# A selective scan with a mixture of experts behind it, on one core: w_down in halves, softplus three steps apart, the x load and the x1 store at other steps, and x + D xn of two chunks by TensorE

## The chip, the core and the metric

The kernel runs on one core of a Trainium2 chip. A core has five engines with a queue of instructions each: TensorE (PE in the profile, PEld for its weight loads), VectorE (DVE), ScalarE (ACT), GpSimd (POOL) and SyncE (SP), which here only issues DMAs. They meet at semaphores. The metric is the device time of one execution in microseconds (us), and less is better. All data are fp32.

## The reference

The input x has 4096 tokens of 512 channels. Two residual layers follow each other:

```python
x = x + selective_scan(layernorm(x), ...)      # D_STATE = 16, DT_RANK = 128
x = x + moe(layernorm(x), ...)                 # 8 experts, top 2, H = 512

def selective_scan(u, delta, A, B, C, D):      # delta = softplus(u Wx Wdt + bias)
    # dA = exp(delta * A), dBu = (delta * u) * B, for each channel and state
    h = dA_t * h + dBu_t
    y_t = sum over the 16 states of h * C_t
    return y + u * D

# moe: rms norm, router logits, top 2 of 8, the tokens sorted by expert,
# (gelu(x Wgate) * (x Wup)) Wdown for each, weighted and added back to its token
```

With xn the normalized x, the first layer's output is x1 = x + D xn + y. The part x + D xn is called the base below.

## The kernel before

**Chunks and steps.** The tokens are cut into NC = 8 chunks of CH = 512. One chunk of the scan is UNITS = 64 steps, 4 channel blocks k for each of 16 states n, 512 steps in all. In step st ScalarE makes the decay (L725, exp, into one of two PSUM banks), GpSimd makes dbu = du * B (L569, up to 8 steps ahead, BR), VectorE runs the scan (L881), TensorE transposes h back to tokens (L1126, two banks), and VectorE adds h * C into x1 (L897). In chunks 0 and 1 and in a part of chunk 2 ScalarE and TensorE take over half of these additions (L739, L1136).

**What else is hung on the steps.** Each engine's program is one loop over the steps, with tables that say at which step s of 64 a piece of other work stands. The prologue prepares the next chunk c: statistics of x (DV_ST = 12), the norm (AC_XN = 22), transposes to u (PE_U), the low-rank projections, softplus (softplus_1 and softplus_2 on ScalarE from AC_Z, then time_step L573 and times_u L577 on GpSimd from GP_DELTA), and the base on GpSimd: skip (L587, D xn) and residual (L591, + x) from GP_BASE = 42, one of them per step. The epilogue handles the chunk just scanned: the x1 store to `out` (sp_x1), norm, routing, and scattering its rows sorted by expert from GpSimd (L553, step 35 on). softplus_1 of block k waits until time_step of block k - 2 has read zabs, which has two buffers.

**Experts.** 71 tiles of 128 sorted rows. A tile is four gate and four up pieces (L1190), the transposes of the next tile's rows (L1178), and four products with w_down (L1202) for the tile before. A planner deals the pieces out over the steps, by room(s), a table of how many TensorE passes a step has free beside VectorE's work; 41 tiles are done within the scan and the others behind it. The weights of a tile come by two DMAs, w_gu (2 MB, two buffers) and w_down (1 MB; one buffer up to tile 36, two after). The product of tile g into PSUM and gelu (L774 to L780, with a table load on either side) run on ScalarE between the decays.

**What sets the order of the DMAs.** SyncE has one queue. In step order it issues the B rows for step st + 12 (brep, four steps at a time, L459), the x load (step SP_XIN = 2 of the chunk), the x1 store (step 7), sorted rows and w_gu and w_down at the steps of the planner. Each waits for its buffer: w_gu of tile g for the up product of tile g - 2, w_down for the down product before it. Whatever stands behind a waiting DMA waits too. GpSimd issues the scatter of rows and the additions into `out` (L598) itself.

**x1 has two buffers.** skip of chunk c writes the buffer of chunk c - 2, and for c >= 2 waits until that chunk's store has landed (`gp.wait_ge(S["x1_stored"], c * 16)`).

## Time and profile before

| | |
|---|---|
| median of 3 runs | 1496.84 us (1488.23 to 1497.01) |
| the profiled execution | 1494.94 us |
| its span, first to last instruction | 1493.2 us |
| TensorE clock granted, mean over the span | 0.958 |
| TensorE, VectorE, ScalarE, GpSimd busy | 1316.1, 1069.6, 873.1, 1015.3 us |
| DMA | 333.00 MB, mean 223 GB/s |
| dbu on GpSimd, x512, mean | 1434 ns |
| scan on VectorE, x512, mean | 1272 ns |
| down product, 128x512, x432, mean | 617 ns |

Busy time is the union of an engine's instructions. The idle time before an instruction is put down to the engine or DMA whose semaphore came last; "issue" means that the profile shows no such engine. The busy time of L587 or L569 can be drawn longer than the distance to the next instruction, so for a queue without gaps I read distances between starts.

### The profile page before, as it was taken

To read this page: it belongs to the slowest core of one execution; us is meant where nothing else is said; L and a number is where in the kernel's file an instruction comes from. 1 tells how busy PE (TensorE), PEld (TensorE's weight loads), DVE (VectorE), ACT (ScalarE), POOL (GpSimd) and SP (SyncE) were. 2 spreads that over 40 slices of the span, in tenths; PEclk is the share of its full clock that TensorE was granted. 3 is DMA by queue.
4 is the path that set the end of the run, shared out by engine and by line. 5 is a ranking of instruction groups with operands and counts; after the bars stand their busy time and mean duration, and the time that the engine had idled before them with its cause. 6 is when DMAs were issued, how large, how long until landed. Compare 5 with 4: busy or idle time off the path is not lost. (4 is left out here: it accounts for less than half of the span.)

```text
span 1493.2 us, 24974 instructions
## 1 busy us (share of the span) xinstructions
PE 1316.1 (88%) x8222; PEld 977.7 (65%) x8222; DVE 1069.6 (72%) x1545; ACT 873.1 (58%) x1367; POOL 1015.3 (68%) x904
## 2 busy tenths in 40 slices
PE   4687786568989998999899989998979989999996
PEld 2344443336777677767776777676757778888874
DVE  2998997999989999999899989997999200000000
ACT  4677666645765676567656765675555433434432
POOL 4999979969966998699769976997683521111111
PEclk9798899888999999999999999999999999999998
DMA  3112220334697869786978697768786899999994
GB/s 108 49 32 72 71 86 30 99 145 154 211 295 228 256 222 302 246 257 220 322 226 257 217 305 243 254 219 273 251 285 204 285 354 348 338 330 338 327 337 127
DMA packets 152337, 333.00 MB, mean 223 GB/s; under 512 B 31312, under 2 KB 31824, under 8 KB 152208
## 3 DMA queue, kind: packets, MB, share of 16 engines
q1 hardware_dynamic: 136144, 293.31, 57.4%
q0 software_dynamic: 16064, 38.09, 11.1%
q8 instruction: 66, 1.08, 0.3%
q14 instruction: 63, 0.52, 0.1%
HBM read 284.36 MB, written 47.00 MB: 222 GB/s over the span
## 5 line engine op out<-in xcount | busy, mean ns | idle before, releaser
L569 POOL TENSOR_TENSOR dbu<-du,brep 128x512 f32<-128x512 f32 x512 | 674.5, 1434 | 97.6 <-DVE h L881 81.9
L881 DVE TENSOR_TENSOR_SCAN h<-bank,state,dbu 128x512 f32<-128x512 f32 x512 | 647.3, 1272 | 37.5 <-ACT bank L725 31.0
L1190 PEld LDWEIGHTS bank<-xT,w_gu 128*128 128x128 f32 x4544 | 532.6, 192 | 48.8 <-issue 48.8
L725 ACT ACTIVATE bank<-delta,a_neg 128x512 f32<-128x512 f32 x512 | 352.5, 690 | 340.1 <-DVE h L881 337.9
L1190 PE MATMUL bank<-xT,w_gu 128*128 128x128 f32 x4544 | 548.7, 276 | 0.4 <-issue 0.4
L1126 PEld LDWEIGHTS bank<-ident,h 128*128 128x128 f32 x2048 | 248.1, 147 | 256.6 <-DVE x L897 82.8
L1126 PE MATMUL bank<-ident,h 128*128 128x128 f32 x2048 | 330.4, 287 | 95.9 <-DVE x L897 70.4
L897 DVE SCALAR_TENSOR_TENSOR x<-bank,ct,x 128x512 f32<-128x512 f32 x440 | 320.1, 728 | 34.0 <-PE bank L1126 33.7
L598 POOL DMA_INDIRECT out<-ysb,aux x71 | 112.3, 1582 | 286.2 <-ACT ysb L786 223.9
L993 DVE TENSOR_TENSOR act<-act,bank 128x512 f32<-128x512 f32 x71 | 48.5, 683 | 287.1 <-PE bank L1190 287.1
L1202 PE MATMUL bank<-w_down,act 128*128 128x512 f32 x432 | 216.4, 617 | 26.3 <-issue 24.7
L1202 PEld LDWEIGHTS bank<-w_down,act 128*128 128x128 f32 x432 | 74.3, 196 | 78.6 <-issue 76.6
L786 ACT ACTIVATE ysb<-bank,aux 128x512 f32<-128x512 f32 x71 | 48.4, 682 | 116.2 <-PE bank L1202 116.2
L774 ACT ACT_TABLE_LOAD x71 | 91.1, 1283 | 1.3
L780 ACT ACT_TABLE_LOAD x71 | 91.1, 1283 | 1.2
L553 POOL DMA_INDIRECT sorted_rows<-rows,slot x64 | 64.3, 1005 | 37.9 <-DVE slot L950 27.6
L1136 PE MATMUL bank<-xt,ident 128*128 128x512 f32 x144 | 86.0, 683 | 0.0
L771 ACT COPY xT<-bank 128x512 f32<-128x512 f32 x71 | 41.3, 581 | 58.9 <-PE bank L1178 58.9
L778 ACT ACTIVATE act<-bank 128x512 f32<-128x512 f32 x71 | 42.4, 597 | 48.0 <-PE bank L1190 47.5
L1202 PE MATMUL bank<-delta,act 128*128 128x512 f32 x136 | 63.7, 606 | 3.6 <-issue 3.6
L1178 PE MATMUL bank<-ident,xt 128*128 128x128 f32 x284 | 43.8, 277 | 9.6 <-ACT act L778 6.6
L739 ACT ACTIVATE xt<-bank,ct 128x512 f32<-128x512 f32 x72 | 48.4, 673 | 5.1 <-PE bank L1126 5.1
(136 smaller groups left out, 924.8 us busy)
## 6 DMA issues: line engine op xcount, KB each, us to landing
w_gu<-expert_weights SPq DMA_DIRECT2D x71, 2048.0 KB, 9.6
w_down<-expert_weights SPq DMA_DIRECT2D x54, 1024.0 KB, 8.8
brep<-b_rows SPq DMA_DIRECT2D x127, 256.0 KB, 5.3
xt<-sorted_rows SPq DMA_DIRECT2D x71, 256.0 KB, 7.5
delta<-expert_weights SPq DMA_DIRECT2D x17, 1024.0 KB, 9.8
x_in<-x SPq DMA_DIRECT2D x8, 1024.0 KB, 7.9
out<-x SPq DMA_DIRECT2D x8, 1024.0 KB, 12.1
aux<-sorted_rows SPq DMA_DIRECT2D x142, 0.5 KB, 6.2
```

The source lines that it names most:

```text
L553: gp.indirect_dma_start(out=sorted_rows, out_offset=bass.IndirectOffsetOnAxis(ap=slot[:, k // TOP_K, k % TOP_K:k % TOP_K + 1], axis=0), in ...
L569: gp.tensor_tensor(dbu[:, st % BR], du[:, c % 2, k], brep[:, m % BRR], ALU.mult).then_inc(S["dbu_ready"], 1)
L598: gp.indirect_dma_start(out=out, out_offset=bass.IndirectOffsetOnAxis(ap=aux[:, g % AUXR, 0:1].bitcast(I32), axis=0), in_=ysb[:, g % 2], i ...
L725: nc.scalar.activation(da[st % DAR][:], delta[:, c % 2, k], ACT.Exp, scale=a_neg[:, k, n:n + 1])\
L774: nc.scalar.preload_act_table_set("gelu_apprx_tanh_and_others")
L780: nc.scalar.preload_act_table_set("natural_log_exp_and_others")
L881: V.tensor_tensor_scan(h[:, m % HG, k], da[st % DAR][:], dbu[:, st % BR], state[:, n, k:k + 1], ALU.mult, ALU.add).then_inc(S["scan_done"], 1)
L897: V.scalar_tensor_tensor(x1[:, c % 2, t], hT[q % HTR][:], ct[:, c % 2, t, n:n + 1], x1[:, c % 2, t], ALU.mult, ALU.add).then_inc(S["acc_do ...
L1126: last = nc.tensor.transpose(hT[q % HTR][:, k * P:(k + 1) * P], h[:, m % HG, k, t * P:(t + 1) * P], ident[:])
L1136: last = nc.tensor.matmul(ring_bank("y", c, t)[:], ident[:], xt[:, t], start=n == 0, stop=n == states(c) - 1)
L1190: last = nc.tensor.matmul(ring_bank(what, g)[:, j * P:(j + 1) * P], w_gu[:, g % 2, k, half * H + j * P:half * H + (j + 1) * P], xT[:, g % ...
L1202: last = nc.tensor.matmul(ring_bank("o", g)[:], act[:, g % 2, k, :], down_w[b][:, k, :], start=k == 0, stop=k == KB - 1)
```

## The change

Four edits. First, w_down is loaded by two DMAs of two k blocks each, each with its own semaphore; the first half may be asked for once the first two of the four down products before it are done (`down_half`). Second, softplus of the four blocks stands 3 steps apart instead of 2, and begins 3 steps earlier. Third, x of the next chunk but one is asked for at step 54 (the load for chunk 1 ahead of the loop), and x1 is stored at step 33 instead of 7. Fourth, the base of chunks 1 and 2 is made by TensorE: ident times x_in and u times a diagonal matrix of D into one PSUM bank, copied to x1 by ScalarE. The diagonal lies in w_gu's second buffer until the weights of tile 1 are loaded.

```diff
-        EPI = dict(dv_st=3, sp_x1=7, gp_r=14, ac_n=12, gp_rms=15, gp_tag=16, pe_x2=14, ac_x2=15, pe_lgT=19,
+        EPI = dict(dv_st=3, sp_x1=33, gp_r=14, ac_n=12, gp_rms=15, gp_tag=16, pe_x2=14, ac_x2=15, pe_lgT=19,
...
-        SP_XIN, DV_ST, GP_R, AC_XN, PE_U, AC_U = 2, 12, 24, 22, 29, 30
+        SP_XIN, DV_ST, GP_R, AC_XN, PE_U, AC_U = 54, 12, 24, 22, 29, 30
...
-        PE_Z, AC_Z, GP_DELTA, GP_BASE = 47, 48, 57, 42
+        PE_Z, AC_Z, GP_DELTA, GP_BASE = 44, 45, 54, 42
...
+        PE_BASED, PE_BASE, AC_BASE = 2, 56, 57
...
+        down_at = {}
+        for g in range(TILES):
+            for half in range(2):
+                if g == 0:
+                    asked = FIRST_SLOT
+                elif g <= TWO:
+                    asked = piece_step[g, DOWN + KB // 2 * (half + 1) - 1] + 1
+                else:
+                    asked = piece_step[g - 1, PIECES - 1] + 2
+                down_at.setdefault(asked, []).append((g, half))
...
             def load_x(c):
-                wait(sp, "base_ready", c * TB)
+                if c >= 1:
+                    for t in range(TB):
+                        base_made(sp, c - 1, t)
...
+                    before = g - 1 if g <= TWO else g - 2
+                    if half:
+                        full(sp, "o", before)
+                    else:
+                        sp.wait_ge(S["down_half"], before + 1)
...
+            load_x(1)
...
-                    if s == SP_XIN:
-                        load_x(c)
+                    if s == SP_XIN and c < LAST:
+                        load_x(c + 1)
...
-                    if s in range(GP_BASE, GP_BASE + 2 * TB, 2):
+                    if s in range(GP_BASE, GP_BASE + 2 * TB, 2) and c > PE_BASED:
...
+            def copy_base(c, t):
+
+                full(ac, "base", c, t)
+                if t == 0 and c >= 2:
+                    ac.wait_ge(S["x1_stored"], c * 16)
+                nc.scalar.copy(x1[:, c % 2, t], ring_bank("base", c, t)[:]).then_inc(free("base", c, t), 1)
...
+            def base(c, t):
+
+                to = begin("base", c, t)
+                nc.tensor.matmul(to[:], ident[:], x_in[:, t], start=True, stop=False)
+                for k in range(KB):
+                    last = nc.tensor.matmul(to[:, k * P:(k + 1) * P], u[:, k, t * P:(t + 1) * P], d_diag[:, k], start=False,
+                                            stop=k == KB - 1)
+                ended(last, "base", c, t)
```

Three places show how the order of instructions moves. SyncE's queue before, steps 2 to 7 of chunk 4 (x_in is the x load, out<-x the x1 store, brep the B rows):

```order
L420 DMA x_in<-x 128x4x512
...
L477 DMA w_down<-expert_weights 128x4x512
L459 DMA brep<-b_rows 128x512
...
L466 DMA w_gu<-expert_weights 128x4x1024
L449 DMA out<-x 128x4x512
```

The same queue in the changed kernel, steps 30 to 34 of chunk 4 (L512 is a half of w_down, L495 w_gu, L476 the store):

```order
L512 DMA w_down<-expert_weights 128x2x512
L486 DMA brep<-b_rows 128x512
...
L495 DMA w_gu<-expert_weights 128x4x1024
L476 DMA out<-x 128x4x512
...
L512 DMA w_down<-expert_weights 128x2x512
L486 DMA brep<-b_rows 128x512
```

The store has gone from behind the w_gu of step 6 to behind the w_gu of step 32, and the x load has left the place ahead of w_down.

ScalarE's queue before, steps 52 to 54 of chunk 4, from softplus_1 of k = 2 (L708 to L713) to softplus_1 of k = 3; L725 is the decay, L717 softplus_2, L774 to L780 the gelu of a tile:

```order
L708 ACTIVATE zabs<-bank,bdt 128x512
L710 ACTIVATE delta<-bank,bdt 128x512
L713 ACTIVATE zabs<-zabs 128x512
L725 ACTIVATE bank<-delta,a_neg 128x512
L774 ACT_TABLE_LOAD
L778 ACTIVATE act<-bank 128x512
L780 ACT_TABLE_LOAD
L717 ACTIVATE zabs<-zabs 128x512
L725 ACTIVATE bank<-delta,a_neg 128x512
L708 ACTIVATE zabs<-bank,bdt 128x512
```

The same in the changed kernel, steps 51 to 54 (L752 to L757 softplus_1, L761 softplus_2, L769 the decay, L818 to L824 the gelu):

```order
L752 ACTIVATE zabs<-bank,bdt 128x512
L754 ACTIVATE delta<-bank,bdt 128x512
L757 ACTIVATE zabs<-zabs 128x512
L769 ACTIVATE bank<-delta,a_neg 128x512
L761 ACTIVATE zabs<-zabs 128x512
L769 ACTIVATE bank<-delta,a_neg 128x512
L818 ACT_TABLE_LOAD
L822 ACTIVATE act<-bank 128x512
L824 ACT_TABLE_LOAD
L769 ACTIVATE bank<-delta,a_neg 128x512
L752 ACTIVATE zabs<-bank,bdt 128x512
```

The gelu keeps its step; softplus_2 has left the gap between two decays in which the gelu stands.

GpSimd's queue before, from step 42 of chunk 0 on (L587 and L591 are skip and residual, L569 dbu, L573 and L577 time_step and times_u):

```order
L587 TENSOR_TENSOR x<-xn,d_row 128x512
L569 TENSOR_TENSOR dbu<-du,brep 128x512
L591 TENSOR_TENSOR x<-x,x_in 128x512
...
L569 TENSOR_TENSOR dbu<-du,brep 128x512 x8
L573 TENSOR_TENSOR delta<-delta,zabs 128x512
L577 TENSOR_TENSOR du<-delta,u 128x512
L569 TENSOR_TENSOR dbu<-du,brep 128x512 x2
```

The changed kernel there (L605 dbu, L609 and L613 time_step and times_u):

```order
L609 TENSOR_TENSOR delta<-delta,zabs 128x512
L613 TENSOR_TENSOR du<-delta,u 128x512
L605 TENSOR_TENSOR dbu<-du,brep 128x512 x3
L609 TENSOR_TENSOR delta<-delta,zabs 128x512
L613 TENSOR_TENSOR du<-delta,u 128x512
L605 TENSOR_TENSOR dbu<-du,brep 128x512 x3
```

The eight base operations are gone from chunks 0 and 1 of the scan, and three dbu instead of two stand between the pairs.

## Rows read from the trace of the kernel before

**Rows 1.** Windows; start:end, length, PE, PEld, DVE, ACT, POOL busy (x), clock, DMA, GB/s

```profile
33.95:140.51 106.56, 80.05 (x338) 44.19 (x338) 100.56 (x105) 80.24 (x144) 100.53 (x85) 0.87 0.19 52
140.51:264.27 123.76, 93.16 (x394) 50.15 (x394) 109.76 (x147) 82.35 (x148) 112.39 (x102) 0.89 0.22 71
...
553.25:701.78 148.53, 140.90 (x944) 109.00 (x943) 138.08 (x201) 98.94 (x158) 125.68 (x110) 0.99 0.79 256
...
1174.62:1478.35 303.73, 299.77 (x2044) 245.75 (x2045) 23.08 (x51) 117.89 (x133) 57.22 (x43) 0.99 0.98 325
```

**Rows 2.** Waits of VectorE, 403.28 to 999.86; us in total, times, longest

```profile
DVE x L897 <- PE bank L1126: 17.1, 17, 4.8
DVE h L881 <- ACT bank L725: 15.2, 17, 2.5
```

**Rows 3.** Waits of TensorE in the same stretch

```profile
PE bank L1202 <- issue: 18.9, 8, 4.1
```

**Rows 4.** Timeline, chunk 7; start, us, engine, line, operation, idle before it

```profile
1035.32 4.93 PE L1202 MATMUL bank<-w_down,act 128*128 128x512 f32 x6 [5.83 <-issue]
...
1040.72 0.75 DVE L897 SCALAR_TENSOR_TENSOR x<-bank,ct,x 128x512 f32<-128x512 f32 x1 [7.50 <-PE bank L1126]
```

**Rows 5.** SyncE's timeline, and DMA issues of 565 to 572: KB, us to landing

```profile
569.01 0.55 SPq L466 DMA_DIRECT2D w_gu<-expert_weights  x1
569.61 0.62 SPq L449 DMA_DIRECT2D out<-x  x1
...
w_gu<-expert_weights SPq DMA_DIRECT2D x1, 2048.0 KB, 10.3
out<-x SPq DMA_DIRECT2D x1, 1024.0 KB, 12.4
```

**Rows 6.** DMA issues of 551 to 562

```profile
x_in<-x SPq DMA_DIRECT2D x1, 1024.0 KB, 10.6
w_down<-expert_weights SPq DMA_DIRECT2D x1, 1024.0 KB, 11.0
```

**Rows 7.** Timeline of ScalarE and VectorE, chunk 4, steps 53 to 56

```profile
681.61 1.28 ACT L774 ACT_TABLE_LOAD   x1
...
685.35 0.68 ACT L725 ACTIVATE bank<-delta,a_neg 128x512 f32<-128x512 f32 x1
...
686.06 1.28 DVE L881 TENSOR_TENSOR_SCAN h<-bank,state,dbu 128x512 f32<-128x512 f32 x1 [2.51 <-ACT bank L725]
```

**Rows 8.** Timeline of GpSimd (steps 42, 43) and VectorE (step 55), chunk 1

```profile
217.06 1.28 POOL L587 TENSOR_TENSOR x<-xn,d_row 128x512 f32<-128x512 f32 x1
218.29 1.27 POOL L569 TENSOR_TENSOR dbu<-du,brep 128x512 f32<-128x512 f32 x1
...
249.02 1.28 DVE L881 TENSOR_TENSOR_SCAN h<-bank,state,dbu 128x512 f32<-128x512 f32 x1 [4.18 <-ACT bank L725]
```

**Rows 9.** SyncE's timeline at step 32 of chunk 4, DMA issues of 637 to 639

```profile
638.31 0.55 SPq L466 DMA_DIRECT2D w_gu<-expert_weights  x1
...
w_gu<-expert_weights SPq DMA_DIRECT2D x1, 2048.0 KB, 11.2
brep<-b_rows SPq DMA_DIRECT2D x1, 256.0 KB, 12.7
```

**Rows 10.** Timeline of GpSimd (steps 42, 50 to 57) and VectorE (50), chunk 4

```profile
647.89 1.28 POOL L587 TENSOR_TENSOR x<-xn,d_row 128x512 f32<-128x512 f32 x1
...
667.56 10.35 POOL L569 TENSOR_TENSOR dbu<-du,brep 128x512 f32<-128x512 f32 x8
...
672.44 1.27 DVE L881 TENSOR_TENSOR_SCAN h<-bank,state,dbu 128x512 f32<-128x512 f32 x1
```

**Rows 11.** Chain that ended last, in the tail; start, us, what

```profile
1234.95 7.14 PE bank L1190 x64
...
1242.53 3.44 PE bank L1202 x8
```

**Rows 12.** The page's DMA issues, over the whole execution: median us to landing

```profile
w_gu<-expert_weights SPq DMA_DIRECT2D x71, 2048.0 KB, 9.6
```

More of the change, by code:

```diff
@@ L147, in selective_scan_moe_kernel @@
         down_w = [w_down, delta[:, 0]]
+        d_diag = w_gu[:, 1, 0, 0:DM].rearrange("p (k j) -> p k j", j=P)
         xt = sb("xt", [P, XTR, DM])
@@ L169, in selective_scan_moe_kernel @@
         brep_in = [sem(f"brep_in{i}") for i in range(BRR)]
-        w_down_in = [sem(f"w_down_in{i}") for i in range(2)]
+        w_down_in = [[sem(f"w_down_in{i}_{half}") for half in range(2)] for i in range(2)]
         w_gu_in = [sem(f"w_gu_in{i}") for i in range(2)]
@@ L359, in selective_scan_moe_kernel @@
                         take_turn(st, st - s + AC_U + 2 * k, "u", c, k)
+                if s - PE_BASE in range(TB) and c <= PE_BASED:
+                    take_turn(st, st + AC_BASE - PE_BASE, "base", c, s - PE_BASE)
                 for what, first, last in (("rk", PE_RK, AC_RK), ("cb", PE_CB, AC_CB), ("ct", PE_CT, AC_CT)):
@@ L462, in load_gate_up @@
                 wait(sp, "tables", batch_of(g))
+                if g == 1:
+                    full(sp, "base", PE_BASED, TB - 1)
                 if g >= 2:
@@ L467, in load_gate_up, with load_down @@
                   .then_inc(w_gu_in[g % 2], 16)
-            def load_down(g):
+            def load_down(g, half):
                 b, n = down_buffer(g)
@@ L517, in _ @@
                     load_gate_up(gate_up_at[st])
-                if st in down_at:
-                    load_down(down_at[st])
+                for g, half in down_at.get(st, ()):
+                    load_down(g, half)
             sp.wait_ge(S["x1_stored"], 16 * (NC + 1))
@@ L672, in norm_x @@
                     ac.wait_ge(S["stats_ready"], c + 1)
-                    wait(ac, "base_ready", c * TB)
+                    if c >= 1:
+                        base_made(ac, c - 1, TB - 1)
                 nc.scalar.activation(xn[:, t], x_in[:, t], ACT.Identity, bias=nmr[:, 0, t:t + 1],
@@ L842, in _ @@
                             norm_x(c, t)
+                    if s - AC_BASE in range(TB) and c <= PE_BASED:
+                        copy_base(c, s - AC_BASE)
                     if s in range(AC_U, AC_U + 2 * KB, 2):
@@ L1209, in _ @@
             for k in range(KB):
-                last = nc.tensor.matmul(to[:, k * P:(k + 1) * P], ones[:], h[:, 0, 0, k * P:(k + 1) * P], start=True, stop=True)
+                last = nc.tensor.matmul(to[:, k * P:(k + 1) * P], ones[:], d_diag[:, k], start=True, stop=True)
             ended(last, "d")
@@ L1251, in _ @@
                         transpose_c(c)
-                    if s in range(PE_Z, PE_Z + 2 * KB, 2):
-                        time_rank(c, (s - PE_Z) // 2)
+                    if s - PE_BASE in range(TB) and c <= PE_BASED:
+                        base(c, s - PE_BASE)
+                    if s in range(PE_Z, PE_Z + 3 * KB, 3):
+                        time_rank(c, (s - PE_Z) // 3)
                 for g, r in pieces_at.get(st, ()):
```

54 lines of the change are left out of this document (31 added, 23 removed).

## The prediction, made before the changed kernel had run

> **What bounds the kernel now.** I read the engines' busy time stage by stage first [rows 1]. Chunk 0 (33.95 to 140.51 us): VectorE busy 100.56 of 106.56. Chunk 1: VectorE 109.76, GpSimd 112.39 of 123.76. Chunks 3 to 6 last 149 us each, and in one of them VectorE is busy 138.08 and TensorE 140.90 of 148.53: both are near the bound, so a stall is worth its length only while TensorE has idle time left (148.53 - 140.90 = 7.6 a chunk). After the scans, from 1174.62 to 1478.35, TensorE is busy 299.77 of 303.73. Steps and tiles per chunk are fixed by the program, so I look for idle time of VectorE inside the scans, and add it up.
>
> Next, who VectorE waits for in chunks 3 to 6 [rows 2]: 17.1 us for TensorE's transposes of h and 15.2 us for ScalarE's decay, single waits up to 4.8 and 2.5. Then what TensorE waits for in the same stretch [rows 3]: 18.9 us before the down product (L1202), put down to "issue" because no engine released it. The chunk 7 case shows the chain: TensorE idle 5.83 before L1202, then VectorE idle 7.50 for L1126 [rows 4]. It is the DMA of w_down. SyncE's queue serves what it is given in order here: w_gu at 569.01 took 10.3, the x1 store issued 0.60 later took 12.4, so it landed 582.0, 2.7 behind w_gu [rows 5]; at the start of chunk 4 x_in took 10.6, and w_down, issued after it, 11.0 [rows 6].
>
> The decay waits: in chunk 4 ScalarE begins the gelu block (table load, gelu, table load) at 681.61 and the decay, behind one more softplus operation, only at 685.35; scan 56 starts at 686.06 after 2.51 idle [rows 7]. In chunk 1 VectorE waits 4.18 for ScalarE, whose softplus waits for GpSimd's delta; GpSimd's queue is without a gap, since eight skip and residual operations stand between its dbu, 1.23 apart [rows 8].
>
> **The change, part by part.**
>
> (a) x1 stored at step 33, x asked for at step 54, w_down in halves: the stalls at steps 7 to 16. They cost VectorE 17.1 us in chunks 3 to 6 [rows 2], of which I strike 2 for the small waits among the 17, which follow no stall, and 7.5 in chunk 7 [rows 4]: 22.6. Taking the store out of the queue ahead of w_down brings its landing forward by 2.7 [rows 5], taking x_in out by about 3, and the first half need carry only 512 KB and is asked for two products earlier. TensorE's idle times there, up to 4.1 in chunks 3 to 6 [rows 3], are covered; the 5.83 of chunk 7 [rows 4] nearly. I take 18.5 of 22.6, since TensorE has only 7.6 us idle per chunk and will bind now and then. Bounds: 9 (TensorE binds, half is left) and 23.
>
> (b) Softplus three steps apart. ScalarE then has before the decay of step 56 only the gelu block, 3.2 us, without L717, and one softplus pair less just ahead. By two steps of 1.83 less one decay of 0.63 this fits but for some 0.3, so 2.51 would fall to about 0.4: 2.1 in each of chunks 3 to 6, 1.0 in chunk 2 (there the idle is 1.3).
>
> (c) But the store at step 33 stands in SyncE's order behind the gate-up load of step 32, which waits for TensorE and is issued at 638.31, and takes 11.2: 649.5 [rows 9]. The store then lands 2.7 later [rows 5], about 652.3. GpSimd's first skip of step 42 waits for just that store, and starts at 647.89 today [rows 10]; today's store at step 7 is long down. So GpSimd stands 4.4 us. (In chunk 2, where few tiles run yet, it is 7 steps ahead and can pay.) What is behind it: all its dbu. From the skip to the end of the chunk GpSimd has no gap, so it is late from there on. The dbu of step 50, the first of eight, begins at 667.56 and is done 668.8, and VectorE takes it at 672.44 [rows 10]: 3.6 us in hand. So VectorE waits 4.4 - 3.6 = 0.8 to 1.0 near step 50. With no lead left, delta of k=0 (GpSimd step 54) is done 6.2 us after that dbu (4 more dbu of 1.23 and one operation of 1.27), while ScalarE wants it 3.6 us after: its softplus of k=2 and the decays behind it are 2.6 late, of which VectorE sees 1.2; and the gelu block behind them has lost its cover: 1.3. Sum 0.9 + 1.2 + 1.3 = 3.4 in chunk 4. Chunks 3, 5 and 6 run the same steps, and I take the same for them: 13.6, where 4 x 2.51 = 10.0 stood. (b) and (c) together in chunks 3 to 6: a loss of 3.6, instead of (b)'s gain of 8.4. Bounds: +8.4 (the store is early) and -15 (each of the four stands twice as long).
>
> (d) x + D xn by TensorE for chunks 1 and 2, in chunks 0 and 1 of the scan. GpSimd loses 8 operations, at 1.23 us each [rows 8]: 9.8 us a chunk. TensorE gains 4 x (one 128x512 product at 3.44/8 = 0.43, four 128x128 at 7.14/64 = 0.11 [rows 11]) = 3.5 us per chunk, beside 106.56 - 80.05 = 26.5 and 30.6 idle; ScalarE 4 copies at steps 57 to 60, each no longer than its decay, 0.69 [rows 7], beside 26 us idle in chunk 0 and 41 in chunk 1 [rows 1]. Both are costed at nothing, by that idle time; without it they are 3.5 and 2.8 us a chunk. In chunk 1 GpSimd is the bound from step 42 to the chunk's end: dbu 43 starts at 217.06 instead of 218.29, and 21 dbu, four pairs and no skip bring dbu 64 to about 254.4, against 264.2. VectorE's own pace (1.5 us a step from 219.7 at step 43) plus one or two ScalarE stalls gives 253 to 254.5. I take 9.5; bounds 5 and 12. In chunk 0 VectorE has 106.56 - 100.56 = 6.0 idle, most of it for ScalarE around the softplus. A softplus is four operations of about 0.55, so ScalarE's load falls from 2.2 + 2 x 1.0 (decay and its share of the scaling) = 4.2 us per two steps to 2.2 + 3 x 1.0 = 5.2 per three, where VectorE wants 4.5: half the stall stays. I take 2.5; bounds 0 and 4.7. SyncE now holds the x load of step 54 until ScalarE's step 60 in these two chunks, and the brep loads queue behind it: the one for step 68 lands about 8 us later, some 2 us before GpSimd asks for it. Nothing, at the price of 1 or 2 us.
>
> (e) The tail. Tiles left and their order stay. The 3.6 us stall at 1203.4 may shrink with the first half's earlier landing: 1. A pair of halves costs two issues of 0.55 us on SyncE [rows 9], which waits most of the time.
>
> Sum: 18.5 + 1.0 - 3.6 + 9.5 + 2.5 + 1 = 28.9. The profiled execution took 1494.94 (span 1493.2 and 1.7 around it), so 1466. That execution is 1.9 below the median of the three runs, 1496.84, so 1466 is 0.979 of the median.
>
> A rule that speaks against the halves: the trace has the brep load, 256 KB, issued 0.66 behind a w_gu, 12.7 to landing against its 11.2, so one DMA more behind a busy queue costs 0.66 + 12.7 - 11.2 = 2.2 us at most, data included [rows 9]. The Trainium skill ("DMA: Bandwidth & Descriptors", Anatomy of one DMA) gives each DMA about 2.0 us fixed, mostly the completion receipt, plus its bytes at 436 GB/s. By that, in full and in series, every tile of the tail would wait up to 2 us longer for its weights; by the row, at most 2.2 with the data of 256 KB in it, and the 4.5 in hand there (rival D) take it.
>
> **Rivals.**
> A: the store is in time. If its packets finish beside those of w_gu, GpSimd never stands at step 42, and (b) counts in full: 8.4 + 3.6 = 12.0 us more, 1454. For it: the queue is served by 16 engines; against it: the store of step 7 landed behind the w_gu issued just before it [rows 5]. The Trainium skill (same page, Queues, rings and completion order) says that completion is not first-in first-out for one issuing engine; by that the store could come down before w_gu, as in this rival. No run here shows that yet.
> B: TensorE binds. It has 7.6 us idle in a chunk; if the pieces fall so that VectorE gets only half of (a), and GpSimd's lateness in (c) costs as said, the sum is 28.9 - 9.5 = 19.4, and 1475.5; with (b) and (c) at -10 too, 1482.
> C: no change within 1%: (a) halved and (c) at its bound -15 leave 28.9 - 9.5 - 11.4 = 8.0: 1487.
> D, slower: the tail. It holds 28 tiles, 11.01 apart (7.14, 3.44 and a transpose). The w_gu of a tile is asked for when the gate and up products two tiles before it end, so at 1242.09 - 11.01 = 1231.1 for the tile that begins at 1234.95 + 11.01 = 1245.96 [rows 11]; with the median 9.6 to landing [rows 12] it is there at 1240.7, some 4.5 to 5 us in hand; I use 4.5. What a second DMA costs beyond that each tile pays: at 4.5 + 28.9/28 = 5.5 us the gain is gone, at 6.5 the time is about 1523. The most that a row shows for one DMA more is 2.2.
>
> **Chances.** Forecast (1459 to 1473) 0.50, A (1448 to 1458) 0.20, B (1474 to 1482) 0.18, C 0.08, D 0.04. About 1% is what a measurement of this kernel can tell from no change, here a time under 1481.9: faster 0.87 (B's upper end taken off), same 0.09, slower 0.04. The range for 8 in 10, 1450 to 1479, takes in most of A and of B.
>
> **What the new profile would show.** (a) TensorE's idle before the down product in chunks 3 to 7 falls from about 25 us to under 5, and steps 7 to 16 run without a VectorE wait over 1 us. (b, c) GpSimd's first skip of chunks 3 to 6 carries a wait of 4 to 6 us for the DMA out<-x1, ScalarE's softplus of k=2 waits for GpSimd; scan 56 still has idle ahead. If neither is there, A. (d) chunk 1 lasts 114 us instead of 123.8, chunk 0 104. (e) tiles in the tail 11.0 us apart as now. I am wrong if VectorE's waits for TensorE stay near 17 us in chunks 3 to 6: then TensorE, not the DMA, set them.

## The result and the profile after

| | before | changed |
|---|---|---|
| median of 9 runs | 1491.61 us (1488.23 to 1497.01) | 1481.43 us (1478.58 to 1484.28) |
| the profiled execution | 1494.94 us | 1479.55 us |
| its span | 1493.2 us | 1477.8 us |

The ratio of changed to before is 0.9926, 95% interval 0.9908 to 0.9944. So the change is 0.74% faster, not the 2% that I forecast, and 1481.43 lies 2.4 us above the upper end of my range. The interval keeps clear of 1, so the difference is real, though smaller than the 1% that I had taken for the least that can be told. The time lies at the upper end of rival B's (1475.5 to 1482), though not for its reason. The medians are 10.2 us apart and the two profiled executions 15.4, since that of before lay 3.3 above its median and that of the changed kernel 1.9 below; what follows explains the 15.4.

By windows, the stages that answer to [rows 1]. Columns: start:end, length, then busy time of PE, PEld, DVE, ACT, POOL, the clock, DMA share, GB/s.

```profile
33.77:141.43 107.66, 83.20 (x378) 47.78 (x378) 100.35 (x106) 81.83 (x148) 94.53 (x79) 0.90 0.14 41
141.43:257.87 116.44, 95.01 (x436) 53.41 (x434) 109.14 (x148) 83.57 (x152) 101.86 (x94) 0.93 0.23 74
...
544.27:693.22 148.95, 140.64 (x945) 108.27 (x944) 137.72 (x202) 99.19 (x158) 125.71 (x110) 1.00 0.80 255
...
1155.88:1462.95 307.07, 300.71 (x2046) 246.10 (x2046) 22.91 (x51) 117.92 (x133) 57.53 (x44) 0.99 0.97 324
```

Chunk 0 became 1.1 us longer, chunk 1 7.3 shorter, chunk 4 0.4 longer, and the stretch of the tail 3.3 longer. Chunk 4 is the surprise: the stall that I wanted to remove is gone, and its time has come back.

Waits of VectorE, TensorE and GpSimd in chunks 3 to 6 (396.33 to 990), which answer to [rows 2, 3]. Columns: us in total, times, longest.

```profile
DVE h L927 <- ACT bank L769: 20.3, 29, 1.3
DVE h L927 <- POOL dbu L605: 16.8, 17, 2.4
...
PE bank L1258 <- DMA w_down<-expert_weights: 1.4, 3, 0.7
...
POOL x L623 <- DMA out<-x: 30.4, 4, 8.2
```

VectorE's 17.1 us for TensorE are gone from the list, and TensorE waits 1.4 us for w_down where it stood 18.9. In their place VectorE waits 16.8 us for GpSimd's dbu, for which it did not wait before, and GpSimd waits 30.4 us, 7.2 to 8.2 in each of the four chunks, for the DMA out<-x, the x1 store. The chain is seen in chunk 4. Timeline of GpSimd, then of SyncE (L589 scatters rows, L623 is the first skip, L495 w_gu, L476 the store, L512 a half of w_down):

```profile
633.09 1.00 POOL L589 DMA_INDIRECT sorted_rows<-rows,slot  x1 [0.16 <-issue]
642.29 1.26 POOL L623 TENSOR_TENSOR x<-xn,d_row 128x512 f32<-128x512 f32 x1 [8.21 <-DMA out<-x]
```

```profile
625.21 0.56 SPq L495 DMA_DIRECT2D w_gu<-expert_weights  x1
625.82 0.62 SPq L476 DMA_DIRECT2D out<-x  x1
630.41 0.39 SPq L512 DMA_DIRECT2D w_down<-expert_weights  x1
```

The DMA queues and the DMAs issued while that store was in flight, 625.2 to 642.1, by the DMA view (q1 carries SyncE's DMAs, q0 GpSimd's; packets, MB, share of the 16 engines; then KB each and us to landing):

```profile
q1 hardware_dynamic: 1587, 4.15, 73.5%
q0 software_dynamic: 464, 1.33, 25.1%
...
w_gu<-expert_weights SPq DMA_DIRECT2D x1, 2048.0 KB, 13.0
out<-x SPq DMA_DIRECT2D x1, 1024.0 KB, 16.2
```

The store was issued 0.61 us behind w_gu, as I had read from the order of SyncE's queue. It landed at 642.1. GpSimd had been ready since 634.08.

### The profile page after: what moved, and what is told of

It reads as the page before. It is cut to its first block, busy times and chain, and to the rows that moved or that the text cites. A ratio compares the mean times of both kernels' runs of the same rounds, so it can differ in the third digit from the quotient of the medians.

```text
span 1477.8 us, 25566 instructions
## 1 busy us (share of the span) xinstructions
PE 1320.7 (89%) x8302; PEld 982.8 (67%) x8302; DVE 1066.9 (72%) x1545; ACT 876.9 (59%) x1375; POOL 996.1 (67%) x888
## 3 DMA queue, kind: packets, MB, share of 16 engines
q8 instruction: 66, 1.08, 0.3%
## 4 chain that ended last, share of the span: by engine, by line
PE 40%; POOL 27%; issue 11%; DVE 9%; DMA 7%; ACT 5%; SPq 1%; DVEq 0%; POOLq 0%; ACTq 0%
PE bank L1245 20%; POOL dbu L605 17%; PE bank L1258 10%; DMA out<-x 4%; PE bank L1181 4%; DVE x L943 3%; DVE h L927 3%; PE bank L1210 2%; POOL delta L609 2%; POOL out L634 2%; POOL x L627 2%; POOL du L613 1%; POOL x L623 1%; PE bank L1233 1%; DVE st L908 1%
## 5 line engine op out<-in xcount | busy, mean ns | idle before, releaser
L605 POOL TENSOR_TENSOR dbu<-du,brep 128x512 f32<-128x512 f32 x512 | 670.9, 1444 | 75.1 <-DVE h L927 50.7
L1245 PEld LDWEIGHTS bank<-xT,w_gu 128*128 128x128 f32 x4544 | 535.3, 193 | 52.7 <-issue 52.7
L1245 PE MATMUL bank<-xT,w_gu 128*128 128x128 f32 x4544 | 553.0, 276 | 6.4 <-issue 6.2
L769 ACT ACTIVATE bank<-delta,a_neg 128x512 f32<-128x512 f32 x512 | 352.1, 689 | 334.4 <-DVE h L927 331.9
L1181 PEld LDWEIGHTS bank<-ident,h 128*128 128x128 f32 x2048 | 243.8, 146 | 254.7 <-DVE x L943 89.6
L1258 PE MATMUL bank<-w_down,act 128*128 128x512 f32 x432 | 209.0, 597 | 3.9 <-DMA w_down<-expert_weights 1.4
L589 POOL DMA_INDIRECT sorted_rows<-rows,slot x64 | 64.6, 1010 | 43.3 <-DVE slot L996 33.1
L1191 PE MATMUL bank<-xt,ident 128*128 128x512 f32 x144 | 82.2, 656 | 0.0
L623 POOL TENSOR_TENSOR x<-xn,d_row 128x512 f32<-128x512 f32 x24 | 34.9, 1456 | 39.8 <-DMA out<-x 38.0
L783 ACT ACTIVATE xt<-bank,ct 128x512 f32<-128x512 f32 x72 | 48.5, 673 | 8.4 <-PE bank L1181 8.3
## 6 DMA issues: line engine op xcount, KB each, us to landing
out<-x SPq DMA_DIRECT2D x8, 1024.0 KB, 15.2
```

Of the source, the lines that this page charges most:

```text
L589: gp.indirect_dma_start(out=sorted_rows, out_offset=bass.IndirectOffsetOnAxis(ap=slot[:, k // TOP_K, k % TOP_K:k % TOP_K + 1], axis=0), in ...
L605: gp.tensor_tensor(dbu[:, st % BR], du[:, c % 2, k], brep[:, m % BRR], ALU.mult).then_inc(S["dbu_ready"], 1)
L769: nc.scalar.activation(da[st % DAR][:], delta[:, c % 2, k], ACT.Exp, scale=a_neg[:, k, n:n + 1])\
L1181: last = nc.tensor.transpose(hT[q % HTR][:, k * P:(k + 1) * P], h[:, m % HG, k, t * P:(t + 1) * P], ident[:])
L1191: last = nc.tensor.matmul(ring_bank("y", c, t)[:], ident[:], xt[:, t], start=n == 0, stop=n == states(c) - 1)
L1245: last = nc.tensor.matmul(ring_bank(what, g)[:, j * P:(j + 1) * P], w_gu[:, g % 2, k, half * H + j * P:half * H + (j + 1) * P], xT[:, g % ...
```

## The experiments

The ratio is that to the kernel before, which was measured again beside each group (medians 1490.81 to 1492.98); "s17" is the changed kernel with the store at step 17, the base of most of the others. "Chunks 3 to 7" is the distance from the first scan of chunk 3 to the last of chunk 7, "tail" what follows it to the end of the span; both are of the one profiled execution. The two pairs of kernels that have the same work in chunks 3 to 7 agree there within 0.4 us (changed with and without the base by TensorE, and the two rows with the old room(s)), while the tails of the last two, the same work too, differ by 3.2.

| kernel | median us | ratio, 95% interval | chunk 0 | chunk 1 | chunks 3 to 7 | tail |
|---|---|---|---|---|---|---|
| before | 1491.61 | | 106.6 | 123.8 | 743.5 | 346.4 |
| changed | 1481.43 | 0.9926 [0.9908, 0.9944] | 107.7 | 116.4 | 731.8 | 349.7 |
| store at 17 (s17) | 1457.78 | 0.9779 [0.9755, 0.9803] | 107.6 | 116.4 | 709.9 | 349.3 |
| store at 7 | 1486.83 | 0.9960 [0.9942, 0.9978] | 107.6 | 116.4 | 736.6 | 353.0 |
| store at 31 | 1459.20 | 0.9773 [0.9743, 0.9804] | 107.6 | 116.4 | 710.1 | 349.6 |
| before, store at 17 | 1473.15 | 0.9879 [0.9852, 0.9906] | 106.6 | 123.8 | 723.9 | 345.3 |
| s17, w_down whole | 1468.22 | 0.9840 [0.9813, 0.9866] | 107.6 | 116.4 | 718.3 | 351.7 |
| s17, x at step 2 | 1471.99 | 0.9868 [0.9848, 0.9888] | 107.7 | 116.4 | 724.5 | 351.1 |
| s17, softplus 2 apart | 1463.06 | 0.9808 [0.9788, 0.9827] | 108.4 | 116.1 | 716.8 | 348.0 |
| s17, old room(s) | 1456.51 | 0.9758 [0.9733, 0.9783] | 108.1 | 116.4 | 712.2 | 345.0 |
| s17, old room(s), one base | 1456.58 | 0.9757 [0.9732, 0.9782] | 107.0 | 116.5 | 712.3 | 348.2 |
| changed, base by GpSimd | 1487.30 | 0.9966 [0.9949, 0.9982] | 106.6 | 123.8 | 732.1 | 352.8 |
| changed, w_gu first | 1481.16 | 0.9927 [0.9907, 0.9946] | 107.6 | 116.4 | 734.1 | 347.3 |
| s17, B and C at 41, base copies at 58 | 1462.33 | 0.9801 [0.9774, 0.9829] | 110.3 | 119.3 | 708.3 | 350.8 |

### Where the store stands

The first question was whether the late store holds the kernel up, or TensorE, which was nearly full in chunks 3 to 6. (Here and in the three edits like it, the same number is changed in EPI_FIRST too, the table for the first chunk's epilogue.)

```diff
-        EPI = dict(dv_st=3, sp_x1=33, gp_r=14, ac_n=12, gp_rms=15, gp_tag=16, pe_x2=14, ac_x2=15, pe_lgT=19,
+        EPI = dict(dv_st=3, sp_x1=17, gp_r=14, ac_n=12, gp_rms=15, gp_tag=16, pe_x2=14, ac_x2=15, pe_lgT=19,
```

> The changed kernel with the x1 store of chunks 0 to 6 at step 17 instead of 33, behind the w_down halves of steps 14 and 15 and ahead of the w_gu of step 21. Theory S (the store lands late and holds GpSimd's first skip at step 42): the five waits of 7 to 8 us before L623 go, the steps 44 to 55 of chunks 3 to 6 lose about 5.4 us each (4.2 at steps 44 to 49, 1.2 at step 53), so 21 us less than the changed kernel's 1481: about 1460, ratio to before 0.979. Theory T (TensorE is full in these chunks, and GpSimd's lateness only fills idle time): the waits of GpSimd go, the chunks keep 148 us, 1478 to 1481.

Measured: 1457.78, 23.7 us under the changed kernel. The same stretch of VectorE's waits, chunks 3 to 6 (390 to 965):

```profile
DVE h L927 <- ACT bank L769: 9.1, 20, 0.9
DVE act L1039 <- PE bank L1245: 8.2, 8, 1.4
DVE x L943 <- PE bank L1181: 0.5, 1, 0.5
```

No wait for GpSimd's dbu is left, and chunk 4 lasts 142.41 us, with TensorE busy in 138.71 of them:

```profile
538.13:680.54 142.41, 138.71 (x944) 108.47 (x943) 137.18 (x201) 99.20 (x158) 125.73 (x110) 1.00 0.84 267
```

So the same TensorE work (944 matmul records, 945 in the changed kernel) fits into 6.5 us less. The theory that it binds fell.

The store back at its old step, with all else changed:

```diff
-        EPI = dict(dv_st=3, sp_x1=33, gp_r=14, ac_n=12, gp_rms=15, gp_tag=16, pe_x2=14, ac_x2=15, pe_lgT=19,
+        EPI = dict(dv_st=3, sp_x1=7, gp_r=14, ac_n=12, gp_rms=15, gp_tag=16, pe_x2=14, ac_x2=15, pe_lgT=19,
```

> The changed kernel with the x1 store of chunks 0 to 6 back at step 7; x load at step 54, halves and the rest stay. Theory S: no wait of GpSimd at step 42, 21 us back; but the store again stands ahead of w_down of steps 14 and 15, which then lands 2.7 us or more later: a stall of 0 to 2 us per chunk. 1460 to 1470. If the x load at step 2 alone had made the stalls of steps 7 to 16, it is as fast as with the store at step 17. Theory T: 1478 to 1485.

A miss: 1486.83, slower than the changed kernel, where I had expected 1460 to 1470. GpSimd no longer waits for the store, but TensorE waits for w_down. TensorE's waits in chunks 3 to 6 (395.69 to 986.55):

```profile
PE bank L1258 <- DMA w_down<-expert_weights: 20.9, 9, 5.0
```

And step 14 of chunk 4: SyncE's timeline, then the DMA view's issues of 562.5 to 564.6 with KB and us to landing, then TensorE's timeline when the weights are there.

```profile
562.30 0.56 SPq L495 DMA_DIRECT2D w_gu<-expert_weights  x1
562.90 0.62 SPq L476 DMA_DIRECT2D out<-x  x1
564.29 0.38 SPq L512 DMA_DIRECT2D w_down<-expert_weights  x1
```

```profile
w_gu<-expert_weights SPq DMA_DIRECT2D x1, 2048.0 KB, 9.7
out<-x SPq DMA_DIRECT2D x1, 1024.0 KB, 12.2
w_down<-expert_weights SPq DMA_DIRECT2D x1, 512.0 KB, 13.4
```

```profile
577.83 2.03 PE L1258 MATMUL bank<-w_down,act 128*128 128x512 f32 x2 [4.89 <-DMA w_down<-expert_weights]
```

Three megabytes stand ahead of the half, and the 512 KB take 13.4 us, where the median of this kernel's halves is 9.2. At step 7 the store delays w_down, at step 33 w_gu delays the store. Against s17 the first costs 3.4 to 6.3 us in each of chunks 3 to 7, the second 5.1 to 6.5 in each of chunks 3 to 6.

The last of this group separates "late" from "behind w_gu". Two steps earlier, the store stands ahead of the w_gu that waits for TensorE:

```diff
-        EPI = dict(dv_st=3, sp_x1=33, gp_r=14, ac_n=12, gp_rms=15, gp_tag=16, pe_x2=14, ac_x2=15, pe_lgT=19,
+        EPI = dict(dv_st=3, sp_x1=31, gp_r=14, ac_n=12, gp_rms=15, gp_tag=16, pe_x2=14, ac_x2=15, pe_lgT=19,
```

> The changed kernel with the x1 store two steps earlier, at step 31 instead of 33: in SyncE's order it then stands ahead of the w_gu that waits for TensorE, not behind it, and can be issued some 7 us sooner (about 618 instead of 625.8 in chunk 4). Theory L (only the late landing holds GpSimd): it lands near 631, GpSimd comes to its first skip at 634, so the wait for it is gone or under 1 us, chunks 3 to 6 last 142.5 to 143.5, 1458 to 1462. Rival M (a megabyte anywhere near w_gu and w_down costs what it costs, as at step 7): w_gu of step 32 or the halves of w_down behind it are late instead, and the time stays at 1475 or above.

Measured: 1459.20, all but equal to s17. SyncE's timeline in chunk 4, then the store among the DMA view's issues of 611 to 612.5:

```profile
611.21 0.89 SPq L476 DMA_DIRECT2D out<-x  x1
613.17 0.37 SPq L512 DMA_DIRECT2D w_down<-expert_weights  x1
613.64 0.71 SPq L486 DMA_DIRECT2D brep<-b_rows  x1
621.01 0.56 SPq L495 DMA_DIRECT2D w_gu<-expert_weights  x1
```

```profile
out<-x SPq DMA_DIRECT2D x1, 1024.0 KB, 13.1
```

The store goes out at 611.21, though VectorE is only at step 30: SyncE knows no steps, it issues what comes next as soon as its semaphore allows. It lands at 624.3, long before GpSimd wants it. w_gu is issued 9.8 us later, at 621.01: behind it the store had to wait for that. Counted from the first scan of the chunk, the store is issued 10.4 us earlier than in the changed kernel and lands 13.6 earlier; the late issue is the larger part, the longer transfer (16.2 against 13.1) the rest. Two steps in the table are 22 us of the kernel.

The same number alone, in the kernel before:

```diff
-        EPI = dict(dv_st=3, sp_x1=7, gp_r=14, ac_n=12, gp_rms=15, gp_tag=16, pe_x2=14, ac_x2=15, pe_lgT=19,
+        EPI = dict(dv_st=3, sp_x1=17, gp_r=14, ac_n=12, gp_rms=15, gp_tag=16, pe_x2=14, ac_x2=15, pe_lgT=19,
```

> The kernel before with one number changed: the x1 store at step 17 instead of 7. Theory Q (the store ahead of w_down sets the stall at steps 13 to 15): that stall, some 3 us in each of chunks 3 to 7, goes, those at step 6 and at the gelu stay: 1493 - 15 = 1478. Rival (nothing is gained without the halves and the early x load, since TensorE or the next transfer binds): within 3 us of 1493.

Measured: 1473.15. This one number gives 17.7 us (before, measured beside it, took 1490.81), more than all four edits together with the store at 33. The stall at step 15 of chunk 5 (5.15 us for that step before) is gone (2.49). The one at steps 6 to 8, for the w_down behind x_in, stays: TensorE waits up to 2.7 us there.

### What the other DMA edits give

w_down whole again, with the store at 17:

```diff
-                    if half:
-                        full(sp, "o", before)
-                    else:
-                        sp.wait_ge(S["down_half"], before + 1)
+                    full(sp, "o", before)
...
-                for g, half in down_at.get(st, ()):
-                    load_down(g, half)
+                for g, half in down_at.get(st, ()):
+                    if half:
+                        load_down(g, half)
...
-                ks = slice(half * KB // 2, (half + 1) * KB // 2)
+                ks = slice(0, KB)
```

> The changed kernel with the x1 store at step 17 and w_down loaded by one DMA per tile again, asked for after the fourth product, as before the change. Theory Q (the store's place in SyncE's queue decides, the halves add little): chunks 3 to 6 stay at 142.4 us within 1 us each, and what remains is the tail, which may get its 3 us back (346.4 instead of 349.3 us after the last scan): 1453 to 1460. Theory H (the halves are what removed the stalls at steps 6 and 7): the w_down of the tile at step 6 is asked for 1.2 us later and takes 1 us longer, so TensorE stands 2 to 2.5 us more before the down product in each of chunks 3 to 7, 10 to 12 us in all: 1467 to 1470.

x back at step 2:

```diff
-        SP_XIN, DV_ST, GP_R, AC_XN, PE_U, AC_U = 54, 12, 24, 22, 29, 30
+        SP_XIN, DV_ST, GP_R, AC_XN, PE_U, AC_U = 2, 12, 24, 22, 29, 30
...
-            load_x(1)
...
-                    if s == SP_XIN and c < LAST:
-                        load_x(c + 1)
+                    if s == SP_XIN:
+                        load_x(c)
```

> The changed kernel with the x1 store at step 17 and the x load back at step 2 of the chunk. Theory Q (each megabyte ahead of w_down in the queue costs its transfer): x_in at step 2 stands right ahead of or beside the w_down of the tile at step 6, whose first half lands 2 to 3 us later; chunks 3 to 6 get 2 to 2.5 us longer each: 1466 to 1468. Rival (the halves cover it): within 2 us of 1457.8.

Whole: 1468.22, so taking the halves back costs 10.4 us (9.1 by the ratios), and theory H was right where I had leaned on the store alone. x at step 2: 1471.99, so taking its early load back costs 14.2 (13.3 by the ratios), more than I expected. TensorE's waits in chunks 3 to 6, of the one and of the other, and of s17:

```profile
PE bank L1256 <- DMA w_down<-expert_weights: 13.6, 12, 2.6
```

```profile
PE bank L1257 <- DMA w_down<-expert_weights: 15.5, 7, 3.3
```

```profile
PE bank L1258 <- DMA w_down<-expert_weights: 3.8, 4, 1.3
```

Each of the three DMA edits takes one megabyte, or half of one, from ahead of a w_down that is needed soon: at step 14 of the kernel with the store at 7 the half was asked for at 564.29, and TensorE stood from 572.94 on.

These worths don't add up. In chunks 3 to 7 the halves cost 8.4 us to take back and the early x 14.6. But the kernel before with its store at 17 has neither, and takes only 7.1 more there than s17 with softplus two apart, which has both (723.9 and 716.8). And with the store at 7 the two gave nothing that shows: of the 6.9 us between before and that kernel (743.5 and 736.6), softplus and planner account for 6.8, if they gave there what they gave in s17 (next section). The place of the store, 19.6 us in chunks 3 to 7 by itself, decides; why one of the other two costs more to lack than both is not shown.

### Softplus and the planner

Softplus two apart, from step 47, with the planner's room(s) of before:

```diff
-        PE_Z, AC_Z, GP_DELTA, GP_BASE = 44, 45, 54, 42
+        PE_Z, AC_Z, GP_DELTA, GP_BASE = 47, 48, 57, 42
...
-                    if s == PE_Z + 3 * k:
+                    if s == PE_Z + 2 * k:
```

> The changed kernel with the x1 store at step 17 and the softplus of the four blocks two steps apart again, from step 47 on. Theory B (three apart saves what the prediction put on it, 2.1 us in each of chunks 3 to 6 and 1 in chunk 2): step 55 or 56 has 2 to 2.5 us of idle VectorE time again, and chunks 0 and 1 lose the 2.7 us stall at step 47 that came with the first z product at step 44: 8.4 + 1 - 5.4 = +4, about 1462 against 1457.8. Rival (the spacing gives nothing once GpSimd is in time): only the stall at step 47 goes, 1452.

Then three apart, but room(s) as before, so that the pieces of the tiles fall on their old steps:

```diff
-            passes -= 2 * (s in range(PE_Z, PE_Z + 3 * KB, 3)) + 1 * (s == PE_CT) + 1 * (s == at["pe_lg"])
+            passes -= 2 * (s in range(47, 47 + 2 * KB, 2)) + 1 * (s == PE_CT) + 1 * (s == at["pe_lg"])
```

> The changed kernel with the x1 store at step 17, and the planner's table room(s) as it was before the change (z products counted at steps 47, 49, 51, 53); everything else as changed, so the pieces of the tiles fall on the steps on which they fell before. Theory P (the tail's extra 3 us come from the planner's new phase, by which w_gu is asked for 10.5 us before its use instead of 13.9): TensorE's waits for w_gu in the tail go, 346 us after the last scan instead of 349.3, and the scans stay: 1453 to 1456. Rival H (they come from the second DMA per tile): 1457 to 1459. If the pieces of the tiles now meet the z products of steps 44 and 50, the scans get longer instead, by a few us.

The first took 1463.06, the second 1456.51, s17 1457.78. In a chunk of the three-apart kernels step 55 lasts 2.28 us, where it lasts 4.44 with two apart; but step 45 lasts 3.93 instead of 3.07, since softplus_1 of the first block now stands there. The net is 1.3 to 1.4 us in each of chunks 3 to 5 and 4.5 in chunks 3 to 7. And chunks 0 and 1 together last 224.5 us with two apart, 224.1 with three: in chunk 0 step 47 falls from 3.94 to 1.37 us, and steps 52, 54, 55 and 60 grow to 2.87, 1.67, 1.71 and 3.25. My 1462 for two apart was nearly met by luck: I had expected 9.4 us lost and 5.4 won back in chunks 0 and 1. Measured were 6.9 lost in chunks 3 to 7, 2.3 of them the planner's, and another 0.4 lost in chunks 0 and 1.

The second kernel bears on the tail's 3.3 us. Its tail is 345.0 us against 349.3, with the halves in both. One pair of executions would not show it, since the tail spreads by 3 us, but all do: the five kernels with the old room(s) have tails of 345.0 to 348.2, those with the new one 349.3 to 353.0 (347.3 where w_gu goes first, below). TensorE's waits in the tail, changed kernel:

```profile
PE bank L1245 <- issue: 6.2, 4, 2.6
```

In the three kernels with halves and the old room(s) such waits before L1245 are one each, of 3.2 to 3.9 us; in those with the new one and the rows first they come to 5.9 to 10.9 (with whole loads the line is L1243). In the chain that ended last of the changed kernel the longest stands between two tiles:

```profile
1173.72 3.44 PE bank L1258 x8
1177.16 2.61 issue
1179.77 8.83 PE bank L1245 x64
```

Before, w_gu of tile 60 was issued 13.9 us before its use. In the changed kernel it is 10.9, with 10.8 to landing. The planner's new table had shifted its tiles by some steps, and with them the order in which rows and weights are asked for. The price of the old table is 2.3 us in the scans and 0.5 in chunk 0, so the whole, 1456.51, missed the 1453 to 1456 of my theory and can't be told from s17's 1457.78. Swapping w_gu and the rows where both fall on one step is a smaller remedy:

```diff
-                if st in rows_at:
-                    load_rows(rows_at[st])
                 if st in gate_up_at:
                     load_gate_up(gate_up_at[st])
+                if st in rows_at:
+                    load_rows(rows_at[st])
```

> The changed kernel with the two SyncE calls of one step swapped: w_gu first, then the sorted rows. In the changed kernel both fall on the same steps in the tail (0, 8, 16 ... of 64) and rows stand first; w_gu is issued 1.5 to 4 us later after its buffer is free than before, and TensorE waits 6.2 us for w_gu. Theory O (this order costs the tail its slack): the tail is 3 us shorter, 1478, and TensorE's waits before L1245 fall under 1 us. Rival H (the second DMA per w_down takes the bandwidth): the waits stay, 1481.

The tail fell from 349.7 to 347.3, but chunks 3 to 7 grew by 2.4, and the whole stayed at 1481.16: no gain. The waits before L1245 fell to 3.8 us, not under 1 as I had expected.

### The base by TensorE

```diff
-        PE_BASED, PE_BASE, AC_BASE = 2, 56, 57
+        PE_BASED, PE_BASE, AC_BASE = 0, 56, 57
...
-                if g == 1:
-                    full(sp, "base", PE_BASED, TB - 1)
```

> The changed kernel with x + D xn of chunks 1 and 2 back on GpSimd (eight operations of 1.23 us per chunk in chunks 0 and 1); TensorE's and ScalarE's base work is gone. If the sum's term (d) was right but other things hid it: chunk 1 gets 9 to 10 us longer, about 1491. If TensorE's base at steps 56 to 59 costs what VectorE waits there (1.9 us a chunk) and the softplus spacing alone removes most of chunk 1's waits: chunk 0 about 2 shorter, chunk 1 5 to 8 longer, 1485 to 1488.

Measured: 1487.30, 5.9 us over the changed kernel. By the chunks, 123.8 instead of 116.4 in chunk 1, and 106.6 instead of 107.7 in chunk 0: there the base by TensorE costs a microsecond. The changed kernel shows why. TensorE's timeline at step 56 of chunk 0, then from the timelines of ScalarE and VectorE the wait for the fourth tile and the one behind it:

```profile
128.58 1.02 PE L1131 MATMUL bank<-x_in,ident 128*128 128x512 f32 x2
129.44 1.05 PE L1133 MATMUL bank<-w_gu,u 128*128 128x128 f32 x8
130.33 0.60 PE L1181 MATMUL bank<-ident,h 128*128 128x128 f32 x4
```

```profile
137.95 0.59 ACT L727 COPY x<-bank 128x512 f32<-128x512 f32 x1 [1.85 <-PE bank L1133]
```

```profile
138.39 0.75 DVE L943 SCALAR_TENSOR_TENSOR x<-bank,ct,x 128x512 f32<-128x512 f32 x1 [1.11 <-PE bank L1181]
```

One tile of the base takes TensorE from 128.58 to 130.33, 1.75 us, 7.0 a chunk, and four of them come in four consecutive steps, ahead of the transposes for which VectorE waits. Making only chunk 2's base by TensorE, on top of the old room(s):

```diff
-                if s - PE_BASE in range(TB) and c <= PE_BASED:
+                if s - PE_BASE in range(TB) and c == PE_BASED:
...
-                    if s in range(GP_BASE, GP_BASE + 2 * TB, 2) and c > PE_BASED:
+                    if s in range(GP_BASE, GP_BASE + 2 * TB, 2) and c != PE_BASED:
```

> The changed kernel with the x1 store at step 17, the planner's room(s) of before, and only the base of chunk 2 by TensorE (in chunk 1 of the scan); that of chunk 1 is made by GpSimd again, in chunk 0. Theory R (chunk 0 has no use for it: GpSimd does not bind there, and the base costs 1.75 us of TensorE per step at steps 56 to 59): the stalls at steps 60 and 61 of chunk 0 go (2.5 and 3.0 back to 1.8 and 1.8), chunk 0 lasts 106.6 to 107, chunk 1 stays at 116.4, and the whole is 1 to 1.5 us under the same kernel with both bases, 1456.5: about 1455.3. Rival (each base taken from GpSimd gives something): chunk 0 gets longer than 108.1, 1457 or more.

Chunk 0 fell from 108.1 to 107.0 and steps 60 and 61 to 1.82 and 1.83, as expected; the medians did not move, 1456.58 against 1456.51. This profiled execution's tail was 3.2 us longer with the same program in it: a microsecond can't be told from that spread.

The last one tried to part TensorE's kinds of work in the first two chunks:

```diff
-        PE_RK, AC_RK, PE_CB, AC_CB, PE_CT, AC_CT, SP_B = 37, 41, 42, 46, 47, 48, 47
+        PE_RK, AC_RK, PE_CB, AC_CB, PE_CT, AC_CT, SP_B = 37, 41, 41, 46, 47, 48, 47
...
-        PE_BASED, PE_BASE, AC_BASE = 2, 56, 57
+        PE_BASED, PE_BASE, AC_BASE = 2, 56, 58
```

> The changed kernel with the x1 store at step 17, the B and C projection one step earlier (41 to 44), and ScalarE's copies of the base two steps behind TensorE's products instead of one (58 to 61). Theory C (TensorE's work of several kinds on the same steps is what costs 2.7 us at step 47 and 1.9 + 0.7 us at steps 60 and 61 in each of the first two chunks): the stall at step 47 falls to 1.5 or less, those of the base by half, 1453 to 1455. Rival (the work only takes its time wherever it stands): within 1 us of 1457.8.

A miss in both parts: 1462.33, and chunks 0 and 1 grew by 2.7 and 2.8 us. Step 47 lasts 4.44 us instead of 3.94. ScalarE's timeline has the wait there (L783 scales the transposed h), and TensorE's, below it, has the third base tile waiting for a bank which the later copy had not emptied:

```profile
112.35 0.69 ACT L783 ACTIVATE xt<-bank,ct 128x512 f32<-128x512 f32 x1 [3.08 <-PE bank L1181]
```

```profile
136.02 1.13 PE L1131 MATMUL bank<-x_in,ident 128*128 128x512 f32 x2 [1.25 <-ACT x L727]
```

The transposes stand behind a product of the B and C projection and one of z in the same step 44, and moving the projection by one step did not part these two. Why the wait grew from 1.99 to 3.08 us stays open.

## Why the prediction was wrong, step by step

The terms of the sum beside what the profiled executions show (us gained):

| term | predicted | measured | from |
|---|---|---|---|
| (a) DMA stalls, chunks 3 to 7 | 18.5 | 26.7 | 743.5 before, 716.8 in s17 with softplus 2 apart |
| (b) softplus | 8.4 | 4.5 | 716.8, and 712.2 with three apart and the same room(s) |
| planner's new room(s), in the scans | 0 | 2.3 | 712.2, and 709.9 in s17 |
| (c) the late store | -12.0 | -21.9 | 709.9, and 731.8 changed |
| chunk 2 | 1.0 | 0.5 | 139.0, 138.5 |
| (d) chunk 1 | 9.5 | 7.3 | 123.8, 116.4 |
| (d) chunk 0 | 2.5 | -1.1 | 106.6, 107.7 |
| (e) tail | 1.0 | -3.3 | 346.4, 349.7 |
| head | 0 | 0.2 | first scan at 33.95, 33.77 |
| sum | 28.9 | 15.4 | 1493.2, 1477.8 (the terms are rounded) |

**(a) was right, and larger.** The stalls were the DMA's. The store's move alone gives 19.6 of the 26.7 us, the halves and the early x the other 7.1. Of the 26.7, 24.2 lie in steps 0 to 16 of chunks 3 to 7, all but equal to VectorE's waits for TensorE before I struck off the small ones (17.1 + 7.5 = 24.6). The other 2.5 lie in the steps behind: steps 17 and 21 fell from 2.57 and 3.52 us to 1.81 and 3.07 in chunks 3 to 6 of s17 with softplus 2 apart, while step 19 grew from 2.01 to 2.76. That TensorE, late after a stall, makes them longer would fit, but is not shown. I held back 4 us for TensorE, which would bind; it did not.

**(c) is the step that failed, by its size.** Order, place and victim were as predicted. The wait was 8.2 us in chunk 4 and 7.2 to 7.8 in chunks 3, 5 and 6, not 4.4. I had put the landing at 11.2 + 2.7 = 13.9 behind the issue of w_gu and found 642.1 - 625.2 = 16.9; w_gu itself took 13.0, not 11.2. Both prices were rows of other moments. [rows 5] is of step 7, while 0.25 MB of GpSimd's own DMAs ran beside. At step 33 GpSimd is scattering rows: 1.33 MB and 25.1% of the engines' time in the view above. GpSimd was also ready 0.7 earlier (8.9 behind w_gu's issue, not 9.6). 2.9 and 0.7 on top of 4.4 make 8.0. That GpSimd's DMAs made the landing late is argued from these rows: the store took 15.2 to 17.1 us in each of chunks 3 to 7 of the changed kernel and 12.0 to 12.4 before, but no run moved the scatter alone. The Trainium skill ("DMA: Bandwidth & Descriptors", Queues, rings and completion order) says that each DMA engine goes round robin between the queues that have work for it; the traces agree in that the store took 16.2 us beside a second queue with 25.1% of the engines' time and 12.4 beside one with 10.9%. The rest of the step stands well: of 0.9 + 1.2 + 1.3 us for VectorE the last two were 1.08 and 1.28, by VectorE's timeline at steps 53 and 55 of chunk 4:

```profile
672.40 1.28 DVE L927 TENSOR_TENSOR_SCAN h<-bank,state,dbu 128x512 f32<-128x512 f32 x1 [1.08 <-ACT bank L769]
...
677.44 1.28 DVE L927 TENSOR_TENSOR_SCAN h<-bank,state,dbu 128x512 f32<-128x512 f32 x1 [1.28 <-ACT bank L769]
```

The first was 16.8 / 4 = 4.2 instead of 0.9. What goes beyond the 3.6 us in hand reaches VectorE nearly in full, so an error of 3.6 us in GpSimd's wait in chunk 4 is one of 3.3 in VectorE's, and the like in each of four chunks. In chunk 2 GpSimd waited 7.6 us and no scan stood over 0.6, as I had said. My lower bound, 15 lost, was too narrow: the loss of (b) and (c) together was 21.9 - 4.5 = 17.4, and in chunks 3 to 6 alone 23.3 - 4.5 = 18.8.

**(b)** removed the idle time at step 55 as said (2.28 for a step of 1.83), but I did not ask what ScalarE does at step 45, where the softplus now begins: 0.86 us of the 2.16 came back there.

**(d) was mis-sized by a factor.** I divided 3.44 us by the 8 matmuls of [rows 11] and took the quotient, 0.43, for one 128x512 product. Those eight records are four products of the program: a product with w_down is two records here, as are the base's, whose four 128x128 products stand as x8 at L1133. One base tile is 1.75 us, 7.0 a chunk and not 3.5. And "26.5 us idle" of TensorE in chunk 0 are idle over the chunk, not at steps 56 to 61: four tiles in a row there make steps 60 and 61 1.9 us longer in each of chunks 0 and 1. The 2.5 us expected of the spacing in chunk 0 did not come at all (106.6 with the base by GpSimd, as before): steps 52 to 56 became 3.2 us shorter, but step 47 grew from 1.37 to 3.94, and step 63 from 1.18 to 2.01. Step 47 is back at 1.37 with z at step 47, so it is TensorE's first z product, moved to step 44, that takes most of the gain back; I had asked only what ScalarE does.

**(e)** "Tiles left and their order stay": they did not keep their steps. room(s) has PE_Z in it, so an edit for softplus moved the planner, and through it the order of rows and w_gu on SyncE. It could be read from the order of instructions before the prediction. Of the 3.3 us, 2.7 are waits of TensorE. The second DMA per tile, rival D, cost little: with the old room(s) TensorE waited for w_down's halves 0.3, 1.0 and 1.5 us in the whole tail of three kernels, with whole loads not at all, and the tails were 345.0 to 348.2 with halves, 345.3 and 346.4 with whole loads. The Trainium skill (same page, Anatomy of one DMA) gives about 2 us fixed per DMA; its section is on DMAs that GpSimd issues, and these are SyncE's. I had worked out from it up to 2 us for every tile; 1.5 us in a whole tail of 28 tiles was the most.

**The rivals.** A (the store in time, 1454) is what step 17 and 31 give, 1457.8 and 1459.2, but not this change. B and C both rest on (a) halved, since TensorE would bind, and that fell: chunk 4 of s17 is 6.5 us shorter with the same TensorE work. Of B the second clause, (b) and (c) at -10, and of C (c) at its bound were the right place; the measured 17.4 lies beyond both. D has next to nothing for it. Two of its figures were off: its rows give 1245.96 - 1240.7 = 5.3 us in hand, not 4.5 to 5, and its own terms make 1522 and not 1523.

**What was luck.** Against the sum, (c), (d), (e) and (b) lost 9.9, 5.8, 4.3 and 3.9 us. That the time is not further off is owed to (a)'s 8.2 too many and to the planner's 2.3 in the scans, neither of which I had foreseen.
